# A decoder layer on one core: the engines' orders of work written out for all 16 batches instead of one cyclic order

**Profile.** One profiled execution on the slowest core, in us unless ns is written; L12 is line 12 of the kernel. 1 busy time (PEld: TensorE's weight loads), 2 busy tenths in 40 slices (PEclk: granted clock), 3 DMA queues, 4 the chain that ended last, 5 costly groups with the idle time before them and its releaser, 6 DMA issues.

```text
span 1792.9 us, 25413 instructions
## 1 busy us (share of the span) xinstructions
PE 1623.5 (91%) x10423; PEld 1008.5 (56%) x10470; DVE 1381.4 (77%) x1791; ACT 842.2 (47%) x816; POOL 186.4 (10%) x154
## 2 busy tenths in 40 slices
...
DMA packets 100122, 75.73 MB, mean 42 GB/s; under 512 B 6044, under 2 KB 85148, under 8 KB 99496
## 3 DMA queue, kind: packets, MB, share of 16 engines
...
## 4 chain that ended last, share of the span: by engine, by line
PE 80%; DVE 9%; ACT 7%; issue 2%; DMA 1%; POOL 1%; SPq 0%; POOLq 0%; ACTq 0%; DVEq 0%
PE psum L508 12%; PE psum L658 11%; PE psum L685 7%; PE psum L554 6%; PE psum L703 6%; PE psum L532 6%; PE psum L575 6%; PE psum L596 5%; PE psum L609 5%; ACT ffn_mem L734 3%; PE psum L677 2%; PE psum L638 2%; PE psum L542 2%; ACT qdT L734 2%; PE psum L695 2%
## 5 line engine op out<-in xcount | busy, mean ns | idle before, releaser
L1015 DVE TENSOR_REDUCE mneg<-psum 128x4 f32<-128x1024 f32 x256 | 303.7, 1218 | 18.4 <-PE psum L575 16.2
L737 ACT ACTIVATE attn_mem<-psum 128x1024 f32<-128x1024 f32 x256 | 254.7, 1023 | 131.6 <-PE psum L609 129.6
L734 ACT ACTIVATE ffn_mem<-psum 128x1024 f32<-128x1024 f32 x160 | 160.3, 1023 | 239.2 <-PE psum L677 99.2
L575 PE MATMUL psum<-kst,attn_mem 96*128 96x256 bf16 x1024 | 152.8, 278 | 9.5 <-DMA attn_mem<-q_dram 4.6
L1148 POOL TENSOR_TENSOR grstd<-gvare,neg_half 128x1 f32<-128x1 f32 x32 | 18.2, 568 | 1374.4 <-DVE gvare L914 1374.4
L609 PE MATMUL psum<-attn_mem,kst 98*128 98x512 bf16 x512 | 149.5, 389 | 10.1 <-ACT ffn_mem L734 4.6
L825 ACT ACTIVATE ffn_mem<-psum,sc 128x1024 f32<-128x1024 f32 x64 | 71.3, 1114 | 183.1 <-PE psum L658 182.9
L1107 DVE TENSOR_TENSOR ffn_mem<-ffn_mem 128x1024 f32<-128x1024 f32 x128 | 150.4, 1215 | 0.6
L685 PE MATMUL psum<-had,ffn_mem 128*128 128x128 f32 x1024 | 128.9, 280 | 16.5 <-ACT ffn_mem L734 16.5
L596 PE MATMUL psum<-attn_mem,vpad 128*32 128x256 f32 x2048 | 140.3, 393 | 3.3 <-ACT attn_mem L737 3.3
L685 PEld LDWEIGHTS psum<-had,ffn_mem 128*128 128x128 f32 x1024 | 121.6, 193 | 30.0 <-issue 17.6
...
## 6 DMA issues: line engine op xcount, KB each, us to landing
...
```

The lines of the kernel that those rows point to most:

```text
L575: last = mm(region(f"max{u}")[:, i * T:(i + 1) * T], qst[0:KR, GQ * g + i, t * P:(t + 1) * P], kst[0:KR, g, :], start=True, stop=True)
L734: return nc.scalar.activation(dst, src, ACT.Copy)
L737: return nc.scalar.activation(dst, src, ACT.Exp, **kw)
L1015: nc.vector.tensor_reduce(mneg[:, h, t, GQ * g:GQ * (g + 1)], region(f"max{u}").rearrange("p (h t) -> p h t", h=GQ), AX_X, ALU.max, negate ...
```

**Timings so far.**

| What | Value |
|---|---|
| Time, median of 3 executions | 1794.57 us (1793.1 to 1796.3) |
| Span of the profiled execution | 1792.9 us |
| TensorE (PE) busy | 1623.5 us, 91% |
| VectorE (DVE) busy | 1381.4 us, 77% |
| ScalarE (ACT) busy | 842.2 us, 47% |
| GpSimd (POOL) busy | 186.4 us, 10% |
| Chain that ended last, by engine | PE 80%, DVE 9%, ACT 7%, issue 2%, DMA 1%, POOL 1% |

**Reference program.**

```python
# _L0_attn_ref
phi_q = jax.nn.elu(q) + 1.0
phi_k = jax.nn.elu(k) + 1.0
kv_sum = jnp.cumsum(phi_k * v, axis=1)
context = (phi_q * kv_sum).reshape(B, L, D) * SCALE
return jnp.einsum('bld,ed->ble', context, Wo) + bo
# _L0_xattn_ref
scores = jnp.einsum('bkgsd,bktd->bkgst', qh, kh) / scale
weights = jax.nn.softmax(scores, axis=-1)
out = jnp.einsum('bkgst,bktd->bkgsd', weights, vh)
# _L0_ffn_ref, with h_bitlinear(x, w)
xq = act_quant(fwht(x))
wq = weight_quant(w)
return jnp.einsum('bsh,oh->bso', xq, wq)
gate = h_bitlinear(hidden_states, w_gate)
up = h_bitlinear(hidden_states, w_up)
return h_bitlinear(jax.nn.silu(gate) * up, w_down)
# the layer
x = _layernorm(x + _L0_attn_ref(x, L0_attn_Wq, L0_attn_bq, L0_attn_Wk, L0_attn_bk, L0_attn_Wv, L0_attn_bv, L0_attn_Wo, L0_attn_bo), axis=-1)
x = _layernorm(x + _L0_xattn_ref(x, ctx_512, ctx_512), axis=-1)
x = _layernorm(x + _L0_ffn_ref(x, L0_ffn_w_gate, L0_ffn_w_up, L0_ffn_w_down), axis=-1)
```

**Change tried.** The string of one turn becomes, for each engine, a list of all its steps for all 16 batches: `@` gives the batch, and the number behind the slash is the first of the two banks that the step fills. Nothing is skipped any more, and the order and the banks may differ from batch to batch. Each pair of banks has one semaphore that counts its fills, and every reader waits for the count of its own fill. The steps themselves, their instructions and the four pairs of PSUM banks stay; `region`, `fill_begins`, `fill_ends` and `unit_filled` take the batch as an argument. In the middle of the lists the same steps come back for each batch; below, parts of the lists are shown: of TensorE's the beginning, one turn of the middle and the end, of the others the beginning.

```diff
--- before.py
+++ after.py
@@ -45,12 +45,11 @@
...
     NH, NG = D // HD, DK // HD
     GQ = NH // NG
     LIN_SCALE = float(32) ** -0.5
-    SLOT = 1024
+    BANK = 512
     KR = 6 * HD
     KM = KR + 2
     HALF = F // 2
     CONSTS = 8
-    LEAD = 4
     BIASES = 7
     NB = 4
     assert (L, T, D, F, DK) == (256, 256, 512, 2048, 128)
...
         orders = {
-            "pe": """s_pv.7-3/1 x_load-1/0 s_out.1-3/2 t_sum.2-3/1 x_split-2/3 t_quarter.1.3-3/2 t_quarter.2.0-3/2 x_k.0-1/1
-                t_quarter.2.1-3/0 t_quarter.2.2-3/2 t_quarter.2.3-3/0 t_sum.0-2/0 x_k.1-1 x_kst.0-2/3 d_hT-3/0 d_hx-3/2
-                x_v.0-1/0 x_v.1-1 d_qx-3/1 s_max.0-2/2 s_max.1-2/3 t_quarter.0.0-2/1 s_max.2-2/0 c_gate.0-3/1 s_max.3-2/2
-                c_up.0-3/3 s_max.4-2/0 c_gate.1-3/2 s_max.5-2/3 s_max.6-2/1 c_up.1-3/0 t_quarter.0.1-2/0 s_max.7-2/2 x_q.0-1/3
...
+            "sp": """x_fetch@0 t_load.0@0 t_load.1@0 x_fetch@1 x_split@0 x_stack.0@0 x_stack.1@0 t_load.2@0 s_mT.0@0 s_mT.1@0
+                x_fetch@2 x_split@1 x_stack.0@1 x_stack.1@1 s_mT.0@1 s_mT.1@1 x_fetch@3 c_store.0@0 x_split@2 x_stack.0@2
...
+            "pe": """x_load@0/0 x_v.0@0/2 x_v.1@0 x_k.0@0/4 x_k.1@0 x_q.0@0/6 t_sum.0@0/0 x_q.1@0 x_q.2@0 x_q.3@0 x_c@0/4
+                t_quarter.0.0@0/2 t_quarter.0.1@0/0 x_o.0@0/6 x_o.1@0 t_quarter.0.2@0/2 t_quarter.0.3@0/4 x_split@0/0
+                x_kst.0@0/6 x_kst.1@0/2 x_load@1/4 x_k.0@1/6 x_k.1@1 t_sum.1@0/0 x_v.0@1/2 x_v.1@1 s_max.0@0/4 s_max.1@0/0
+                s_max.2@0/6 s_max.3@0/2 t_quarter.1.1@0/4 x_q.0@1/0 t_quarter.1.0@0/6 s_max.4@0/2 x_q.1@1 s_max.5@0/6 x_q.2@1
...
+                x_q.1@2 s_max.7@1/2 x_q.2@2 d_qx@0/4 s_max.8@1/6 x_q.3@2 c_gate.0@0/2 c_gate.1@0/4 c_up.0@0/6 s_mT.0@1/0
+                c_up.1@0/2 c_gate.2@0/4 c_gate.3@0/6 s_scores.0@1/0 c_up.2@0/2 s_scores.1@1/4 c_up.3@0/6 s_pv.0@1/0 x_c@2/2
+                s_max.9@1/4 s_scores.2@1/0 s_scores.3@1/6 c_dT.0.0@0/0 c_dT.0.1@0/6 s_max.10@1/4 c_H.0.0@0/2 s_max.11@1/0
+                s_max.12@1/6 s_scores.4@1/2 c_H.0.1@0/4 s_max.13@1/0 s_max.14@1/2 s_max.15@1/6 x_o.0@2/4 s_scores.5@1/0
+                s_scores.6@1/2 s_mT.1@1/6 x_o.1@2 s_pv.1@1/0 s_scores.7@1/6 s_scores.8@1/0 s_pv.2@1/2 s_scores.9@1/4 s_pv.3@1/6
+                s_scores.10@1/0 s_scores.11@1/2 s_scores.12@1/6 s_scores.13@1/4 s_pv.4@1/0 s_pv.5@1/2 c_dT.1.0@0/0 c_dT.1.1@0/6
+                c_q.0@0/2 c_H.1.0@0/4 c_H.1.1@0/0 s_scores.14@1/6 s_scores.15@1/2 c_dn.0@0/4 x_split@2/0 s_out.0@1/6 s_pv.6@1/2
+                s_pv.7@1/4 x_kst.0@2/6 x_kst.1@2/2 x_load@3/4 c_q.1@0/6 s_out.1@1/2 x_k.0@3/4 c_dn.1@0/0 x_k.1@3 x_v.0@3/2
+                x_v.1@3 d_hT@1/6 s_max.0@2/0 s_max.1@2/4 s_max.2@2/2 d_hx@1/6 s_max.3@2/0 x_q.0@3/4 s_max.4@2/2 s_max.5@2/6
+                s_max.6@2/0 x_q.1@3 s_max.7@2/2 x_q.2@3 d_qx@1/6 s_max.8@2/0 x_q.3@3 c_gate.0@1/2 c_gate.1@1/6 c_up.0@1/0
+                s_mT.0@2/4 c_up.1@1/2 c_gate.2@1/6 c_gate.3@1/0 s_scores.0@2/4 c_up.2@1/2 s_scores.1@2/6 c_up.3@1/0 s_pv.0@2/4
+                x_c@3/2 s_max.9@2/6 s_scores.2@2/4 s_scores.3@2/0 c_dT.0.0@1/4 c_dT.0.1@1/0 s_max.10@2/6 c_H.0.0@1/2
+                s_max.11@2/4 s_max.12@2/0 s_scores.4@2/2 c_H.0.1@1/6 s_max.13@2/4 s_max.14@2/2 s_max.15@2/0 x_o.0@3/6
...
+                x_split@15/4 s_out.0@14/0 s_pv.6@14/2 s_pv.7@14/6 x_kst.0@15/0 x_kst.1@15/2 s_out.1@14/6 c_q.1@13/0 c_dn.1@13/2
+                d_hT@14/6 d_hx@14/0 s_max.0@15/4 s_max.1@15/2 s_max.2@15/6 s_max.3@15/0 s_max.4@15/4 s_max.5@15/2 s_max.6@15/6
+                s_max.7@15/0 d_qx@14/4 s_max.8@15/2 c_gate.0@14/4 c_gate.1@14/6 c_up.0@14/0 s_mT.0@15/2 c_up.1@14/4
...
+                c_dT.1.1@14/0 s_scores.14@15/4 s_scores.15@15/2 c_H.1.0@14/6 c_H.1.1@14/0 c_q.0@14/4 s_out.0@15/6 s_pv.6@15/0
+                c_dn.0@14/4 s_pv.7@15/2 c_q.1@14/6 s_out.1@15/0 c_dn.1@14/4 d_hT@15/2 d_hx@15/6 d_qx@15/0 c_gate.0@15/4
+                c_gate.1@15/2 c_up.0@15/6 c_up.1@15/0 c_gate.2@15/4 c_gate.3@15/2 c_up.2@15/6 c_up.3@15/0 c_dT.0.0@15/4
+                c_dT.0.1@15/2 c_H.0.0@15/6 c_H.0.1@15/0 c_dT.1.0@15/4 c_dT.1.1@15/2 c_H.1.0@15/6 c_H.1.1@15/0 c_q.0@15/4
+                c_dn.0@15/2 c_q.1@15/6 c_dn.1@15/0""",
+            "act": """x_load@0 x_k.1@0 x_q.3@0 t_quarter.0.0@0 t_quarter.0.1@0 t_quarter.0.2@0 t_quarter.0.3@0 x_split@0 x_kst.0@0
+                x_kst.1@0 x_q1@0 x_load@1 x_k.1@1 t_quarter.1.0@0 t_quarter.1.1@0 x_q.3@1 t_quarter.1.2@0 t_quarter.1.3@0
...
+            "dve": """t_abs.0@0 x_k.1@0 x_v.1@0 t_sum.0@0 t_lower.0.1@0 x_q.3@0 t_quarter.0.0@0 t_quarter.0.1@0 t_lower.0.3@0 x_ctx@0
+                t_quarter.0.2@0 t_quarter.0.3@0 x_o.1@0 x_norm@0 x_split@0 x_q2@0 t_abs.1@0 t_sum.1@0 t_lower.1.1@0 x_k.1@1
+                t_quarter.1.0@0 x_v.1@1 t_quarter.1.1@0 s_max.0@0 s_max.1@0 s_max.2@0 s_max.3@0 t_lower.1.3@0 t_quarter.1.2@0
+                t_quarter.1.3@0 s_max.4@0 s_max.5@0 x_q.3@1 s_max.6@0 s_max.7@0 s_max.8@0 s_mT.0@0 x_ctx@1 s_max.9@0 s_max.10@0
+                t_abs.2@0 s_pv.0@0 s_max.11@0 t_sum.2@0 s_max.12@0 s_max.13@0 s_max.14@0 s_max.15@0 x_o.1@1 s_mT.1@0
+                t_quarter.2.0@0 s_pv.1@0 s_pv.2@0 s_pv.3@0 t_lower.2.1@0 t_quarter.2.1@0 t_lower.2.3@0 s_pv.4@0 s_pv.5@0
+                x_norm@1 s_out.0@0 s_pv.6@0 x_split@1 s_pv.7@0 x_q2@1 s_out.1@0 t_quarter.2.2@0 t_quarter.2.3@0 d_ln@0 x_k.1@2
+                d_norm@0 d_had@0 x_v.1@2 s_max.0@1 s_max.1@1 s_max.2@1 s_max.3@1 d_hx@0 s_max.4@1 s_max.5@1 d_qx@0 s_max.6@1
+                s_max.7@1 s_max.8@1 x_q.3@2 c_up.0@0 s_mT.0@1 c_up.1@0 c_fly.0.0@0 c_fly.0.1@0 c_up.2@0 c_fly.0.2@0 s_pv.0@1
+                c_up.3@0 c_fly.0.3@0 s_max.9@1 x_ctx@2 c_fly.1.0@0 s_max.10@1 s_max.11@1 s_max.12@1 c_fly.1.1@0 s_max.13@1
+                s_max.14@1 s_max.15@1 c_H.0.1@0 s_mT.1@1 c_fly.1.2@0 s_pv.1@1 x_o.1@2 s_pv.2@1 s_pv.3@1 c_fly.1.3@0 s_pv.4@1
+                x_norm@2 s_pv.5@1 c_qd.0@0 c_H.1.1@0 c_dn.0@0 s_out.0@1 s_pv.6@1 s_pv.7@1 c_qd.1@0 c_norm.0@0 x_split@2
+                s_out.1@1 d_ln@1 x_q2@2 c_dn.1@0 d_norm@1 c_norm.1@0 d_had@1 x_k.1@3 x_v.1@3 s_max.0@2 s_max.1@2 s_max.2@2
...
+            "pool": """s_copy@0 x_prep@0 t_lower.0.0@0 t_lower.0.2@0 x_o.1@0 x_prep@1 t_lower.1.0@0 t_lower.1.2@0 t_lower.2.0@0 x_o.1@1
...
         }
-
-        def parsed(entry):
-            m, off = (entry[:-2], int(entry[-2:])) if entry[-2] in "+-" else (entry, 0)
-            name, *args = m.split(".")
-            return off, name, tuple(int(a) for a in args)
 
         def unit_of(name, args):
             if name in ("c_dT", "c_H"):
@@ -208,48 +519,50 @@
                 return name[2:].upper()
             return {"x_load": "xT", "x_c": "S", "x_split": "y1T", "d_hT": "hT", "d_hx": "hx", "d_qx": "qxT"}.get(name)
 
-        steps_of, slot_of, fills = {}, {}, []
+        def banks_in(u):
+            return 2
+
+
+        steps_of, place, fills_in = {}, {}, [0] * 8
         for engine, text in orders.items():
             steps_of[engine] = []
             for entry in text.split():
-                entry, *slot = entry.split("/")
-                off, name, args = parsed(entry)
-                steps_of[engine].append((off, name, args))
-                u = unit_of(name, args) if engine == "pe" else None
-                if slot:
-                    slot_of[u] = int(slot[0])
-                if u:
-                    fills.append((off, name, u))
-        last_fill = {u: (off, i) for i, (off, name, u) in enumerate(fills)}
-        chain, place, uses = {}, {}, {}
-        for i, (off, name, u) in sorted(enumerate(fills), key=lambda f: (-f[1][0], f[0])):
-            if last_fill[u] == (off, i):
-                chain[u] = name[0] if name[0] == "t" else f"{'c' if name[0] == 'd' else name[0]}{off:+d}"
-                key = chain[u], slot_of[u]
-                place[u] = (slot_of[u], uses.get(key, 0))
-                uses[key] = place[u][1] + 1
-        filled = {(ch, slot): signal(f"filled_{ch}{slot}", n) for (ch, slot), n in uses.items()}
+                entry, *bank = entry.split("/")
+                entry, n = entry.split("@")
+                name, *args = entry.split(".")
+                args, n = tuple(int(a) for a in args), int(n)
+                steps_of[engine].append((n, name, args))
+                if bank:
+                    b = int(bank[0])
+                    fills_in[b] += 1
+                    place[unit_of(name, args), n] = (b, fills_in[b])
+        filled = [sem(f"filled{b}") for b in range(8)]
         reader = {}
         owner = {}
 
-        def region(u):
-            return psum[:, place[u][0], :]
+        def banks_of(u, n):
+            b = place[u, n][0]
+            return range(b, b + banks_in(u))
+
+        def region(u, n):
+            b = place[u, n][0]
+            return psum[:, BANK * b:BANK * (b + banks_in(u))]
 
         def fill_begins(pe, u, n):
 
-            slot = place[u][0]
-            if slot in owner:
-                batch, v = owner[slot]
-                after(pe, reader[v][0], batch, reader[v][1])
```

(132 more changed lines are left out.)

351 lines of the change are left out of this document (324 added, 27 removed).

**Predicted.** TensorE was taken to set the pace in the middle, with start and end bound otherwise and gains only from idle time. From 1794.6 us, 16 (middle), 24 (start) and 6 (end) were subtracted: 1749 us, range 1715 to 1793.

**After the run.** The kernel now needs 3.7% less time.

The changed kernel takes 1726.63 us (median of 4, 1723.57 to 1728.3) against 1794.4 us beside it: a ratio of 0.9625, 95% interval 0.9611 to 0.9639, or 67.8 us less. The forecast was 1749 us.

What follows compares the result with a forecast made beforehand.

Steps and rivals of the forecast that it cites:

- TensorE as the pace of the middle: Thirteen middle turns: TensorE sets the pace, busy 1264.5 of 1305 us, 40.5 us idle; VectorE, at 1047.5 us, has room.
- gains only out of its idle time: Whole kernel: no instruction is removed, only order and banks differ, so each gain must come out of idle time.
- Three s_max fills over ScalarE's copy: Middle, between d_hT and d_hx: three fills cover the wait for ScalarE's copy, 1.2 us a turn, 16 us in all.
- the strongest way to a slower kernel: Middle: nine close s_max fills, VectorE's reductions hold PSUM pairs, 3 us more waiting a turn, about 1803 us; slower: chance 0.13.
- The wait of c_H: Middle, between c_dT and c_H: the 0.8 us a turn wait is shortened only in places.
- The start: Start stretch: earlier absolute sums of the weights let batch 0's feed-forward begin earlier, 24 us, a little from higher clock.
- weights some 20 us earlier: Start: first sum at VectorE's head, second ahead of batch 0's s_max; weights some 20 us earlier, feed-forward begins earlier.
- The end: End stretch: moving batch 14's work among batch 15's scores gives 6 us.
- most of the end's idle time of TensorE: End stretch: most idle time belongs to batch 15's last feed-forward part, whose order hardly changes; TensorE idles 60.5 us there.

**Why the prediction was right in direction and range, and where a size was off.**

The forecast was 1749 us: 16 us off in the middle, 24 us at the start, 6 us at the end. Measured were 1726.63 us. The cause of the gain is the new order of the steps together with the banks that they fill (no run separates the two), and it comes in three parts: 25.6 us at the start, 26.1 us in thirteen middle turns, 16.3 us at the end, together the 68.0 us between the two profiled spans. With the old order and slots written out in the new code the kernel took 1796.78 us, 0.13% above the kernel before; neither the semaphores that count fills nor the lists themselves bring anything.

- **TensorE as the pace of the middle, and gains only out of its idle time.** Right in kind. Its idle time in the thirteen turns fell from 40.5 to 23.0 us, 17.5 us, near the 16 us forecast. But the stretch shrank by 26.1 us. The other 8.6 us are in TensorE's busy time, 1264.3 before and 1255.7 us after for the same matmuls. The forecast said that each gain must come out of idle time; that is the step that failed. TensorE's busy time is not the sum of its instructions' durations but the time that their records cover, overlaps counted once. Records of groups that follow closely overlap by about 0.17 us, and behind a gap they don't: fewer gaps mean less covered time too. The two traces have 143 gaps of TensorE in the thirteen turns before and 78 after; 65 fewer, at 0.17 us each, are an estimated 11 us, enough for the 8.6 us. That these are all of this kind is worked out from records, not shown by a run.
- **Three s_max fills over ScalarE's copy.** Between d_hT, TensorE's transposes of the feed-forward input, and d_hx, its Hadamard product, ScalarE copies the result, and TensorE waited for it; three fills of scores (s_max) now run meanwhile. The forecast gave 1.2 us a turn to them. The gap took 1.38 us from start to start, so its end is an estimated 18 us of the middle's 26.1 us. With the three fills put behind d_hx in 14 turns the kernel took 43 us more, some 3.1 us a turn: the bare copy (1.20 us), then 0.53 and 0.64 us in which TensorE waited for VectorE to free a PSUM pair, and the lost overlap. Their second use, to give VectorE its 1.2 us reductions early enough, was not seen. The forecast had named that mechanism, nine close fills held up by VectorE's reductions, as the strongest way to a slower kernel, with 3 us a turn. With the three fills early it stays away; with them late it appears, at 1.17 us a turn.
- **The wait of c_H,** the Hadamard product ahead of the down projection, 0.8 us a turn, was expected to shrink only in places. It went altogether, 10.7 us, and one of the same size, 10.1 us in thirteen turns, came up before the transposes c_dT, where ScalarE's exponential still reads the PSUM pair. So the two about cancel, by luck, and the middle's gain is that of d_hx and of several small gaps; these were not tested.
- **The start, 24 us forecast, 25.6 us measured.** Right, and for the reason given, the earlier absolute sums of the feed-forward weights: with the first matrix's steps put back behind batch 0's layer norm (third sum 24.1 us later) the kernel took 24.6 us more. That the size came out so near is in part luck. The forecast counted on weights some 20 us earlier; the third sum came 39.2 us earlier through the change and the first down projection 25.6 us, so 13.6 us were given back: more of batch 0's other work now lies behind that sum. TensorE's granted clock in the stretch rose from 0.85 to 0.91; what that brought, no run shows.
- **The end, 6 us forecast, 16.3 us measured.** This term was mis-sized most. The last batch's feed-forward part alone is as long as it was, as forecast: 74.4 us from its d_hT before, 73.7 us after. But the forecast put most of the end's idle time of TensorE into that part, and it holds 27.4 of the 60.5 us; the larger share lay ahead of it, where the order could reach. What came earlier is batch 15's attention. Its last output transposes started 115.3 us after batch 13's down projection before and 98.4 us after, now between the two halves of batch 14's down projection and not 12 us behind the second one's start. That brings the last batch's d_hT 15.5 us sooner, almost all of the 16.3 us. With the end walking the middle's order the kernel took 18.6 us more: that d_hT came 10.9 us later, so an order of its own for the end does count, and the other 9.4 us of the longer end are in the last batch's feed-forward part, which takes 83.1 us in the middle's order, more than in either kernel.

In sum: forecast 16 + 24 + 6 = 46 us, measured 26.1 + 25.6 + 16.3 = 68.0 us. Start and end were tested by a run each, of the middle only the three fills; that the parts add is taken from the stretches of the two traces.
